# Gathers of expert results that also wait for the last but one gather to land

**Profiler page.** The page is one execution under the profiler, slowest core; times in us unless marked ns, Lnnn a source line. Parts: engine busy times, 40 slices in busy tenths (PEclk is TensorE's granted clock), DMA queues, the critical chain, the costliest instruction groups (busy, mean ns, idle before and its releaser), DMA issues.

```text
span 505.4 us, 11531 instructions
## 1 busy us (share of the span) xinstructions
PE 430.5 (85%) x3175; PEld 367.3 (73%) x3197; DVE 390.6 (77%) x1800; ACT 317.6 (63%) x859; POOL 323.7 (64%) x336
## 2 busy tenths in 40 slices
PE   4799999999998999989889889999999999998100
PEld 3357767777767777677678888998989899898100
DVE  5235798899888899897797458668888988988764
ACT  3578988888977888878657356556564665564000
POOL 2120227767676777866665746877777777777772
PEclk9989999999999999999989599999999999999755
DMA  8634565874455844507410244666677767664522
GB/s 251 193 116 159 180 187 171 293 230 141 140 154 174 232 142 164 166 34 246 133 33 27 75 116 134 167 164 153 175 185 196 187 182 199 180 164 115 145 73 62
DMA packets 82275, 78.84 MB, mean 156 GB/s; under 512 B 7795, under 2 KB 67619, under 8 KB 80934
## 3 DMA queue, kind: packets, MB, share of 16 engines
q1 hardware_dynamic: 73446, 60.99, 41.2%
q0 software_dynamic: 8192, 16.86, 12.0%
q10 hardware_dynamic: 576, 0.26, 0.2%
HBM read 44.44 MB, written 33.65 MB: 154 GB/s over the span
## 4 chain that ended last, share of the span: by engine, by line
PE 44%; DVE 29%; ACT 12%; issue 8%; POOL 3%; DMA 1%; DVEq 1%; ACTq 1%; POOLq 0%; SPq 0%
PE bank L1019 11%; PE bank L1004 10%; PE bank L902 4%; PE bank L880 3%; POOL yy L634 3%; PE bank L862 3%; DVE no_edge L1074 3%; PE bank L872 3%; PE bank L919 3%; DVE row_out L1138 3%; ACT relu L671 2%; PE bank L991 2%; DVE y L1368 2%; DVE bn L1378 2%; ACT prob L675 2%
## 5 line engine op out<-in xcount | busy, mean ns | idle before, releaser
L581 POOL DMA_INDIRECT expert_bins<-row_out,slots x128 | 138.9, 1085 | 51.7 <-issue 40.5
L634 POOL DMA_INDIRECT yy<-expert_results,slots x128 | 138.1, 1079 | 39.0 <-issue 31.4
L786 ACT ACTIVATE hidT<-bank,b_cols 128x128 f32<-128x128 f32 x316 | 86.7, 381 | 77.4 <-PE bank L1004 70.8
L1019 PE MATMUL bank<-w_sb,hidT 128*128 x632 | 94.1, 291 | 0.0
L1004 PE MATMUL bank<-xgT,w_cur 128*128 128x128 f32 x632 | 81.7, 284 | 11.1 <-DVE w_cur L1337 10.2
L1004 PEld LDWEIGHTS bank<-xgT,w_cur 128*128 128x128 f32 x632 | 76.8, 198 | 13.2 <-issue 10.7
L1019 PEld LDWEIGHTS bank<-w_sb,hidT 128*128 128x128 f32 x632 | 84.8, 195 | 2.1
L880 PEld LDWEIGHTS bank<-vh,probT 128*128 128x128 f32 x512 | 63.3, 192 | 14.7 <-issue 13.9
L872 PE MATMUL bank<-featT,qT 128*128 128x512 f32 x128 | 67.1, 606 | 4.0 <-issue 2.0
L1368 DVE SCALAR_TENSOR_TENSOR y<-bank,xg 128x128 f32<-128x128 f32 x158 | 47.3, 342 | 27.4 <-PE bank L1019 27.3
L1096 DVE CUSTOM_DVE_ANT_0 prob<-bank,relu 128x512 f32<-128x512 f32 x64 | 43.4, 680 | 31.0 <-ACT relu L671 30.9
(11 more groups left out here) (143 smaller groups left out, 724.8 us busy)
## 6 DMA issues: line engine op xcount, KB each, us to landing
adj_sb<-in_adj_dram SPq DMA_DIRECT2D x16, 1024.0 KB, 6.5
expert_bins<-xg SPq DMA_DIRECT2D x10, 1032.0 KB, 9.8
expert_results<-y SPq DMA_DIRECT2D x78, 128.0 KB
xg<-expert_bins SPq DMA_DIRECT2D x38, 258.0 KB, 3.7
x_sb<-in_x_dram SPq DMA_DIRECT2D x16, 256.0 KB, 9.8
out_dram<-x_sb SPq DMA_DIRECT2D x15, 256.0 KB
expert_bins<-row_out,slots POOLq DMA_INDIRECT x128
w_all<-in_L_ffn_w_dram SPq DMA_DIRECT2D x1, 2048.0 KB, 13.9
```

What stands on the lines that cost most here:

```text
L581: nc.gpsimd.indirect_dma_start(bins[u], bass.IndirectOffsetOnAxis(ap=slots[:, g, i, j:j + 1], axis=0), row_out[:, r, j, i, :], None).then_ ...
L634: nc.gpsimd.indirect_dma_start(yy[:, b, i, j * D:(j + 1) * D], None, results[0:rows, :], bass.IndirectOffsetOnAxis(ap=slots[:, g, i, j:j + 1],
L786: r = nc.scalar.activation(hidT[:, t % NB, c * P:(c + 1) * P], hidden_of(t, c), ACT.Relu, bias=b1_cols[:, bass.ds(e * FC + c, 1)])
L1019: m2 = mm(out_psum(t), hidT[:, t % NB, c * P:(c + 1) * P], w2_sb[:, bass.ds((e * FC + c) * D, D)], start=False, stop=(c == FC - 1))
```

**Timings so far.**

| | before |
|---|---|
| median of 3 runs | 505.8 us (502.55 to 505.9) |
| the profiled execution | 507.22 us, span 505.4 us |
| busy: PE, DVE, POOL, ACT | 85%, 77%, 64%, 63% |
| granted clock of TensorE, mean | 0.952 |
| gathers (L634) | 128, 138.1 us busy, 39.0 us idle before them |
| scatters (L581) | 128, 138.9 us busy |
| y (L1368) | 158, 47.3 us busy |

**Reference program.**

```python
def _L0_gnn_ref(feat, adj, W, a_1, a_2, a_12, W_1, W_2):
    h = jnp.matmul(feat, W)
    logits = jnp.swapaxes(h @ a_1, 1, 2) + h @ a_2 + (h @ a_12) @ jnp.swapaxes(h, 1, 2)
    ...
    attention = jax.nn.softmax(e, axis=-1)
    h_prime = jnp.matmul(attention, feat)
    return jax.nn.elu(jnp.matmul(feat, W_1) + jnp.matmul(h_prime, W_2))

def _L0_ffn_ref(x, gate_w, gate_b, w1, b1, w2, b2, gamma, beta):
    topk_vals, topk_idx = jax.lax.top_k(x @ gate_w + gate_b, 2)
    topk_w = jax.nn.softmax(topk_vals, axis=-1)
    h = jax.nn.relu(jnp.einsum('bsh,ehf->bsef', x, w1) + b1)
    expert_out = jnp.einsum('bsef,efh->bseh', h, w2) + b2
    sel = jnp.take_along_axis(expert_out, topk_idx[:, :, :, None], axis=2)
    y = x + jnp.sum(topk_w[..., None] * sel, axis=2)
    ...
    return (y - mu) / jnp.sqrt(var + EPS) * gamma + beta
x = x + _L0_gnn_ref(_layernorm(x), adj, ...)
x = x + _L0_ffn_ref(_layernorm(x), ...)
```

**Patch.** Each gather has now its own wait for the gather two before it to have landed. For that the semaphore that counts the landings of a graph's eight gathers is split in two, one for each expert `j` of a token. Gather `(i, j)` of graph g waits for `(i - 1, j)` of the same graph, and with i = 0 for the last `j` of graph g - 1. The last two graphs have no such wait. VectorE waits for both semaphores of a graph where it waited for one. The waits for a count of `y` are the same as before.

```diff
--- before.py
+++ after.py
@@ -214,7 +214,7 @@
         s_st = [sem(f"results_stored_{u}") for u in range(SG)]
         s_place = sem("places_made")
         s_gap, s_gtanh = sem("gap_made"), sem("gate_tanh_made")
-        s_yy = [sem(f"results_loaded_{u}") for u in range(YB)]
+        s_yy = [[sem(f"results_loaded_{u}_{j}") for j in range(K)] for u in range(YB)]
         s_fvar = sem("final_var_made")
         s_sum, s_fs, s_beta = sem("tokens_summed"), sem("final_stats"), sem("beta_added")
         s_centred, s_fmv, s_frs, s_fo = sem("final_centred"), sem("final_mean_var"), sem("final_rstd"), sem("final_made")
@@ -222,7 +222,7 @@
         s_out = sem("out_stored")
         s_b2, s_cut, s_parts = sem("b2_loaded"), sem("b2_cut_steps"), sem("b2_parts_stored")
         s_cleared, s_b2_sum = sem("b2_sum_cleared"), sem("b2_parts_loaded")
-        s_yy_late, s_half_out = sem("late_results_loaded"), sem("last_half_made")
+        s_yy_late, s_half_out = [sem(f"late_results_loaded_{j}") for j in range(K)], sem("last_half_made")
 
         s_settled = {name: sem(f"waited_{name}") for name in ("Pool", "DVE")}
 
@@ -630,7 +630,11 @@
                 for i in range(TPG):
                     for j in range(K):
                         pool.wait_ge(s_y, min(last_tile(g) + 1 + i * K + j, NT))
-                        done = s_yy_late if g == G - 1 and i >= 2 else s_yy[b]
+                        done = s_yy_late[j] if g == G - 1 and i >= 2 else s_yy[b][j]
+                        if i and g < G - 2:
+                            pool.wait_ge(s_yy[b][j], 16 * (TPG * (g // YB) + i))
+                        elif 0 < g < G - 2:
+                            pool.wait_ge(s_yy[(g - 1) % YB][j], 16 * TPG * ((g - 1) // YB + 1))
                         nc.gpsimd.indirect_dma_start(yy[:, b, i, j * D:(j + 1) * D], None, results[0:rows, :],
                                                      bass.IndirectOffsetOnAxis(ap=slots[:, g, i, j:j + 1],
                                                                                axis=0)).then_inc(done, 16)
@@ -1369,7 +1373,8 @@
                                        op0=ALU.mult, op1=ALU.add).then_inc(s_y, 1)
 
             def final_stats(g):
-                dve.wait_ge(s_yy[g % YB], 16 * TPG * K * (g // YB + 1))
+                for j in range(K):
+                    dve.wait_ge(s_yy[g % YB][j], 16 * TPG * (g // YB + 1))
                 wait_for(dve, s_fo, g - AB + 1)
                 V.tensor_tensor(sums_of(g).rearrange("p (a d) -> p a d", a=TPG), yy[:, g % YB, :, 0:D], yy[:, g % YB, :, D:2 * D],
                                 ALU.add).then_inc(s_sum, 1)
@@ -1469,9 +1474,11 @@
                 dve.wait_ge(s_fo, g)
                 for h in range(2):
                     if h == 0:
-                        dve.wait_ge(s_yy[b], 16 * TPG * K * (g // YB) + 16 * 2 * K)
+                        for j in range(K):
+                            dve.wait_ge(s_yy[b][j], 16 * TPG * (g // YB) + 16 * 2)
                     else:
-                        dve.wait_ge(s_yy_late, 16 * 2 * K)
+                        for j in range(K):
+                            dve.wait_ge(s_yy_late[j], 16 * 2)
                     V.tensor_tensor(sums_of(g)[:, 2 * h * P:(2 * h + 2) * P].rearrange("p (a d) -> p a d", a=2),
                                     yy[:, b, 2 * h:2 * h + 2, 0:D], yy[:, b, 2 * h:2 * h + 2, D:2 * D],
                                     ALU.add).then_inc(s_sum, 1)
```

**Predicted.** GpSimd's gather chain was taken to set the end, with nothing absorbing later gathers. Over 56 pairs the new wait added 6 to 13 us; +10 us on 505.8 was taken, giving 515.5 us, 8 in 10 between 506 and 530.

**Outcome.** New time over old: 1.126, so slower.

The changed kernel takes 570.26 us (median of 10 runs, 565.25 to 573.42) against 505.82 us before: 1.126 times, with a 95% interval of 1.122 to 1.131, or about 64 us more. Its profiled execution, with 566.08 us one of the shorter, has a span of 564.3 us where that of before had 505.4, so the traces account for 58.9 us; the other 5 or so lie in the spread between runs (565 to 567 us and 570 to 573), which no trace explains.

What follows compares the result with a forecast made beforehand.

Steps and rivals of the forecast that it cites:

- GpSimd sets the end, and nothing absorbs a later gather: Tile stage: gathers are one chain on GpSimd, 128 in 175.9 us; a later gather in the first fourteen graphs moves the end.
- About 0.1 us from the landing to the next start: New wait on GpSimd: estimated 0.1 us from landing to start, so undisturbed pairs grow from 2.49 to 2.6 us, 6 us at most.
- The landing is between 2.5 and 3.2 us, say 2.9: Gathers of the tile stage: landing between the quiet tail's 2.5 us and 3.2 us with stores under way, taken as 2.9.
- A pair of 3.0 instead of 2.77: Gather pairs on GpSimd: with a landing of 2.9 us a pair takes about 3.0 us, not 2.77; 56 x 0.23 = 13 us.
- 6 and 13: Two estimates of added us over 56 gather pairs: 6 at most if undisturbed, 13 with a 2.9 us landing; +10 taken.
- just touches: New wait on GpSimd: a landing of 2.5 us barely exceeds two undisturbed gathers, 2.49 us, so the wait hardly binds.
- VectorE is held up, but that adds nothing: Tile stage: later gathers hold up VectorE and delay tiles, which have time before GpSimd needs them; nothing added.
- Fewer gathers in flight free the DMA engines and shorten the writing of descriptors: Gathers on GpSimd: descriptor writing falls towards 0.94 us, pairs shrink by 0.1 us, kernel 500 us; faster by over 1%: chance 0.09.

**Why the prediction was wrong.**

The direction and the path were right; the size was not, because one term of the sum, the time from a landing to the start that waits for it, was put at 0.1 us and measured 0.74. Forecast were 515.5 us with a range of 506 to 530; measured were 570.26.

**The main cause.** In the first fourteen graphs a gather now starts only after the one two before it has landed, and GpSimd was the engine that set the end. Two gathers take 3.87 us instead of 2.79; 56 pairs x 1.08 = 60.5 us, which is the loss but for a start that was 1.5 us earlier (the spans of the two traces differ by 58.9 us, the medians of the runs by 64). With the landing waits alone taken out the kernel took 505.7 us, and with the wait moved to the gather four before, with 108 such waits executed where the changed kernel has 110, 506.5.

**"GpSimd sets the end, and nothing absorbs a later gather": right.** Before the change the gathers ran end to end from 320 us on, with no idle time over 0.31 us, in the tile stage each at least 5 us after the `y` that it needs, and the last `acc` started on the last landing. The added time reached the end whole.

**"About 0.1 us from the landing to the next start": wrong, and the step that failed.** It was a guess. Call this time the release. The chain of waits of the changed kernel shows 0.73 to 0.77 us, of which 0.70 is "issue"; 0.74 us is the median of the 91 such steps that the trace shows, and of the 111 of the kernel in which each gather waits for the one just before. The 0.30 us between gathers that wait for nothing was no measure of it: an engine that is still busy with the gather before can have the next one's wait behind it by then. That is a reading; no run takes the 0.70 us apart. The 0.64 us more for each pair than was reckoned make 56 x 0.64 = 36 us, the larger part of the loss.

**"The landing is between 2.5 and 3.2 us, say 2.9": nearly right.** The 2.4/2.5/2.7 us in the profile before came from the last few gathers alone, from 490.8 us on, behind the last tile; the one row nearer the tile stage said 3.2 us. In the changed kernel the trace gives 92 landings of those 112 gathers, 2.4/2.9/5.3 us (min/median/max) and 2.98 on average, so this term was short by 0.08 us, or 56 x 0.08 = 4 us. Beside the work of the tile stage landings take longer. In a kernel in which VectorE no longer reads the gathered results of the first fourteen graphs, the tile stage ends early and gathers run on after it: their median landing is 3.0 us beside it and 2.5 behind it. The page DMA: Bandwidth & Descriptors of the Trainium skill, section Queues, rings and completion order, says that a DMA engine takes turns between its queues packet by packet; by that a gather beside other traffic lands later, and the trace agrees, with 3.0 against 2.5 us, though it does not part the traffic from the other engines' work. Its section Anatomy of one DMA — SWDGE (gpsimd) path puts a transfer at about 2.0 us plus bytes over 436 GB/s, so some 2.15 us (an estimate from that page) for these 64 KB; the quiet landings of 2.4 to 2.5 us agree roughly, the 5.3 us beside traffic does not, and there the measurement decides.

**"A pair of 3.0 instead of 2.77": the sum of both.** The sum was set up rightly, 56 pairs times the growth of a pair, and 10 us were taken from its 6 and 13 (505.8 + 10 is 515.8; 515.5 was written). The growth was 1.08 us and not 0.1 to 0.23. Of the 3.87 us that a pair takes, 2.98 are the landing and 0.74 the release; the rest, 0.15 to 0.17 us or 56 x 0.17 = some 9 us, had no term. It is time in which the landing has come but the gather starts later than 0.74 us after it. About half of it falls on gathers that start right behind another, 1.25 to 1.3 us after it, because the two chains of waits share one engine; the rest is open. With the 13 us of the forecast's own pair of 3.0 us the terms make 13 + 36 + 4 + 9 = 62 us, against 60.5 measured. The forecast said that the new wait "just touches", a landing of 2.5 us against 2.49 us for two undisturbed gathers. With the release it is 2.5 + 0.74 = 3.24 us, and the wait binds even with the quiet landing.

**"VectorE is held up, but that adds nothing": right.** VectorE's waits for gathers before the sums of whole graphs came to 48.1 us, where they had been 7.3; TensorE's granted clock fell from 1.00 to 0.84 between 400 and 440 us, and the last `y` came 54 us later. All that looks like a slower tile stage. With VectorE no longer reading the gathered results of the first fourteen graphs, the last `y` ended at 475.0 us, and the kernel still took 568.3. The tile stage had been slowed by the gathers, behind which the end stood anyway.

**"Fewer gathers in flight free the DMA engines and shorten the writing of descriptors", the way to a faster kernel: the first half held, the second is not shown.** The DMA share fell from 0.71 to 0.46 between 400 and 440 us. GpSimd's 128 gather instructions fell from 138.1 to 131.0 us of busy time, but not for the number in flight: with VectorE no longer reading the results, two in flight and the tile stage at full rate, a gather instruction took 1.06 us on average in the tile stage (from 360 to 478 us), as before the change (from 360 to 473 us), and 0.94 behind the last tile. With the 7 us of shorter instructions came 68 us more of idle time before them.

One label misleads. The profile puts 25.1 us of GpSimd's idle time down to `y`. The gather at 518.71 us, named as released by `y`, needs 140 of them, and the 140th had ended at 499.21. It waited for a landing as the others did. In the part with the landing wait no gather from the third graph on started less than 14 us after the `y` that it needs.

**What to carry to other kernels.**

A wait on the completion of a DMA makes a loop of it: its period is about the landing plus the release of the waiting engine, divided by the number in flight. Compare that with the pace of the engine that sets the end before adding such a wait; here one in flight gave 3.54 us for each gather, two 1.93, and four were enough to reach the engine's own 1.40. Take the landing from the busy stretch, and the release from a wait that binds: the gap between instructions that wait for nothing is another quantity. Look also at which transfers a profile's landing time stands for; here it was that of the last few of 128.

**What the runs showed of the hardware.**

- From the landing of a gather to the start of the gather that waited on it: 0.70 us of issue, 0.74 in all in the median, with one or with two gathers in flight. Gathers that wait for nothing follow each other by 0.30 us.
- A gather of 64 KB lands 2.4 to 2.5 us after its start with little else on the DMA engines, and up to 5.3 us beside the loads and stores of the tile stage, where the median is 2.9 to 3.3.
- 108 executed waits that do not bind cost at most 0.7% on this queue (506.5 us against 505.4).
